# Expert weights loaded behind the last transposes, eleven mask copies as DMAs, and sigmoid pieces spread over four tiles

**Profile.** The page is one execution under the profiler, slowest core; times in us unless marked ns, Lnnn a source line. Parts: engine busy times, 40 slices in busy tenths (PEclk is TensorE's granted clock), DMA queues, the critical chain, the costliest instruction groups (busy, mean ns, idle before and its releaser), DMA issues.

```text
span 674.1 us, 16818 instructions; the slowest of 8 cores (663.8 to 674.1 us)
## 1 busy us (share of the span) xinstructions
PE 631.2 (94%) x6754; PEld 473.2 (70%) x6754; DVE 447.7 (66%) x853; ACT 465.0 (69%) x621; POOL 517.8 (77%) x345
## 2 busy tenths in 40 slices
PE   5899999999999999989998997999999978889997
PEld 4456777767777777767776675787777777757886
DVE  5687666666665665654788755446666777789944
ACT  3697777778777665765876675657776977646633
POOL 6589889889888876886898897769997744758820
PEclk9999999999999999999999999899999999969999
DMA  8689999999999999999999999999999983334000
GB/s 249 190 165 217 216 238 182 225 210 246 227 223 214 206 239 180 169 249 227 232 209 245 206 233 193 233 194 251 239 223 198 225 195 117 74 75 174 2 1 4
DMA packets 370477, 128.04 MB, mean 190 GB/s; under 512 B 354432, under 2 KB 360928, under 8 KB 370016
## 3 DMA queue, kind: packets, MB, share of 16 engines
q1 hardware_dynamic: 358304, 105.20, 83.3%
q10 hardware_dynamic: 12096, 21.77, 12.6%
HBM read 36.43 MB, written 0.11 MB: 54 GB/s over the span
## 4 chain that ended last, share of the span: by engine, by line
PE 51%; DMA 13%; POOL 11%; DVE 9%; issue 8%; SPq 4%; ACT 3%; POOLq 0%; DVEq 0%; ACTq 0%
PE ps L774 17%; PE ps L635 7%; PE ps L637 7%; PE ps L636 6%; DMA W<-work 4%; DMA W<-third_probabilities 4%; DMA W<-W 3%; POOL third_probabilities L583 3%; POOL W L583 3%; PE ps L975 3%; POOL work L583 3%; SPq L426 3%; PE ps L1020 2%; DVE tile_score_maxima L1449 2%; PE ps L953 2%
## 5 line engine op out<-in xcount | busy, mean ns | idle before, releaser
L1449 DVE TENSOR_REDUCE tile_score_maxima<-ps 128x1 f32<-128x1500 f32 x112 | 192.4, 1718 | 144.3 <-PE ps L637 144.3
L774 PE MATMUL ps<-context_rows,W 128*128 128x128 bf16 (+1 forms) x2688 | 251.2, 220 | 11.3 <-DMA W<-work 5.4
L774 PEld LDWEIGHTS ps<-context_rows,W 128*128 128x128 bf16 (+1 forms) x2688 | 211.1, 96 | 19.6 <-issue 10.4
L774 PE MATMUL ps<-context_rows_low,W 128*128 128x128 bf16 x1344 | 165.4, 218 | 0.0
L1134 ACT ACTIVATE work<-ps,minus_maxima 128x1500 f32<-128x1500 f32 x75 | 113.2, 1509 | 67.3 <-DVE minus_maxima L1456 67.3
L583 POOL TENSOR_TENSOR work<-work 128x1500 bf16<-128x1500 f32 x38 | 116.2, 3057 | 31.0 <-ACT work L1144 26.0
L583 POOL TENSOR_TENSOR third_probabilities<-third_probabilities 128x1500 bf16<-128x1500 f32 x37 | 112.4, 3038 | 35.8 <-ACT third_probabilities L1144 32.4
L774 PEld LDWEIGHTS ps<-context_rows_low,W 128*128 128x128 bf16 x1344 | 130.2, 97 | 5.9 <-issue 1.4
L635 PE MATMUL ps<-context_T,queries_outputs 128*128 128x500 bf16 x336 | 128.7, 383 | 1.8 <-DVE rcol L1514 1.6
L583 POOL TENSOR_TENSOR W<-work,x_rows 128x1500 bf16<-128x1500 f32 x37 | 112.7, 3045 | 20.8 <-ACT x_rows L1144 15.1
L637 PE MATMUL ps<-context_T,queries_outputs 128*128 128x500 bf16 x336 | 128.5, 382 | 0.0
(11 more groups left out here) (279 smaller groups left out, 926.5 us busy)
## 6 DMA issues: line engine op xcount, KB each, us to landing
context_rows<-in_ctx_rows ACTq DMA_DIRECT2D x42, 256.0 KB, 4.0
context_T<-in_ctx_T ACTq DMA_DIRECT2D x42, 250.0 KB, 4.3
W<-in_W SPq DMA_DIRECT2D x3, 768.0 KB, 6.0
M_N_split<-in_V SPq DMA_DIRECT2D x1, 2048.0 KB, 8.1
context_rows<-in_ctx_rows SPq DMA_DIRECT2D x6, 256.0 KB, 7.9
context_T<-in_ctx_T SPq DMA_DIRECT2D x6, 250.0 KB, 7.3
queries_outputs<-M_N_split SPq DMA_DIRECT2D x32, 46.9 KB, 2.1
W<-in_W SPq DMA_DIRECT2D x5, 256.0 KB, 5.1
```

Of the source, the lines that this page charges most:

```text
L774: last = pe.matmul(outputs_of(tau), v[0:n, a, c, :], cx_part(b % 2, low, slice(C * c, C * (c + 1)))[0:n], start=a + c + low == 0, stop=a = ...
L1449: dve.tensor_reduce(m_raw[:, tau % 4:tau % 4 + 1], scores_of(tau), mybir.AxisListType.XY, ALU.max, negate=True).then_inc(sem("m_raw"), 1)
```

**Starting point.**

| what | before |
|---|---|
| time, median of 3 runs | 678.55 us (677.26 to 704.35) |
| the profiled execution's own time | 675.84 us |
| its span on the slowest core, on all cores | 674.1 us, 663.8 to 674.1 us |
| mean granted TensorE clock of the cores | 0.987 to 0.992 |
| PE busy | 631.2 us, 94% |
| GpSimd busy | 517.8 us, 77% |
| ScalarE, VectorE busy | 465.0 us, 69%; 447.7 us, 66% |
| SyncE's queue, share of 16 DMA engines | 83.3%, 105.20 MB |
| ScalarE's queue, share of 16 DMA engines | 12.6%, 21.77 MB |
| chain that ended last | PE 51%, DMA 13%, POOL 11%, DVE 9%, issue 8%, SPq 4%, ACT 3% |

**Reference program.**

```python
# x (16, 56, 128), ctx_1024 (16, 1500, 128), mask (1, 1, 56, 1500)
x = x + tanh(g_xattn[0]) * L0_xattn(layernorm(x), ctx, ctx)       # 16 heads of 64, softmax over 1500 keys
x = x + tanh(g_ffn[0])   * L0_ffn(layernorm(x))                   # 8 experts, W1 (8,128,512), W2 (8,512,128)
x = x + tanh(g_xattn[1]) * L1_xattn(layernorm(x), ctx, ctx, mask) # 16 heads of 8, masked softmax
x = x + tanh(g_ffn[1])   * L1_ffn(layernorm(x))                   # 8 gated experts, top 2 per token

def L0_ffn(x):
    S = sigmoid(x @ Wg).T                      # (8, 896)
    G, I = top_k(S, 224)                       # each expert picks its tokens among all 896
    hid = gelu(einsum('ekh,ehf->ekf', x[I], W1) + b1)
    out = (einsum('ekf,efh->ekh', hid, W2) + b2) * G
    return scatter_add(I, out)

def L1_xattn(q, k, v, mask, ...):
    scores = where(mask == 0, -1e9, q_heads @ k_heads.T / sqrt(8))
    return softmax(scores) @ v_heads @ w_o.T
```

**Change tried.** The five early W1 loads leave the tile loop and are issued behind the transposes of tile 111, ahead of the other weight loads. All eleven mask copies of VectorE (four at tiles 109 and 110, one ahead of the own tokens' sigmoid, six behind the gates) become DMAs on SyncE's queue from the mask rows to the slice, 107 x 1500 bf16 each: four for the first batch behind the last weight load, seven for the second when the own rows are turned. The key rows of either batch then wait until all eleven have landed. ScalarE keeps its five. The second group's four sigmoid pieces run at tiles 108, 109, 110 and 111 in place of two each at 108 and 109. ScalarE's first shift is taken ahead of its wait for the last query tiles.

```diff
-             108: (("sigmoid", 1, 0), ("sigmoid", 1, 1)), 109: (("sigmoid", 1, 2), ("sigmoid", 1, 3))}
+             108: (("sigmoid", 1, 0),), 109: (("sigmoid", 1, 1),), 110: (("sigmoid", 1, 2),), 111: (("sigmoid", 1, 3),)}
-W1_EARLY = {52: 0, 59: 1, 66: 2, 73: 3, 80: 7}
+W1_FIRST = (0, 1, 2, 3, 7)
-MASK_BY_VECTOR = {TILES - 3: ((0, 0), (0, 1)), TILES - 2: ((0, 2), (0, 3))}
 MASK_BY_SCALAR = {TILES - 3: ((0, 4), (0, 5), (0, 6), (0, 7), (1, 2))}
-MASK_LAST = tuple((1, j) for j in (0, 1, 3, 4, 5, 6, 7))
+MASK_BY_DMA = ((0, 1, 2, 3), (0, 1, 3, 4, 5, 6, 7))
...
                 sp.dma_start_transpose(turned[tau % RING][:, 1], prob_rows[tau % RING][1]).then_inc(sem(f"turned_lo{tau % RING}"), 16)
-                if tau in W1_EARLY:
-                    sp.wait_ge(sem("fold_lo"), 8)
-                    sp.wait_ge(sem("ob_mm"), 1)
-                    e = W1_EARLY[tau]
-                    sp.dma_start(W1[:, e], W1_d[:, e]).then_inc(sem("ld_W1"), 16)
-
+
+            sp.wait_ge(sem("fold_lo"), 8)
+            sp.wait_ge(sem("ob_mm"), 1)
+            for e in W1_FIRST:
+                sp.dma_start(W1[:, e], W1_d[:, e]).then_inc(sem("ld_W1"), 16)
             sp.wait_ge(sem("pv_mm"), TILES - 2)
             sp.dma_start(W2[:, 0:3], W2_d[:, 0:3]).then_inc(sem("ld_W2a"), 16)
...
             sp.dma_start(W2[:, 6:E], W2_d[:, 6:E]).then_inc(sem("ld_W2c"), 16)
 
+            sp.wait_ge(sem("g_proj"), OWN_PART)
+            sp.wait_ge(sem("shift_ones"), 1)
+            sp.wait_ge(sem("mbias"), 1)
             for b in range(OWN_B):
-                sp.wait_ge(sem(f"ks_mask{b}"), T1)
+                if b:
+                    sp.wait_ge(sem("rows_turned"), 1)
+                for j in MASK_BY_DMA[b]:
+                    sp.dma_start(ks[0:KS_ROWS, b, j], mask_rows[0:KS_ROWS, :]).then_inc(sem("masks_moved"), 16)
+
+            sp.wait_ge(sem("ks_mask"), STEPS1 - sum(map(len, MASK_BY_DMA)))
+            sp.wait_ge(sem("masks_moved"), 16 * sum(map(len, MASK_BY_DMA)))
+            for b in range(OWN_B):
                 sp.wait_ge(sem("kv_lo"), 3 * (b + 1))
...
+            shift(0)
             act.wait_ge(sem("qs_lo"), T1 // 2)
-            shift(0)
...
-                for part in MASK_BY_VECTOR.get(g, ()):
-                    copy_mask(part)
...
             dve.tensor_copy(xn_own, turned_rows(0)).then_inc(sem("g_xn"), 1)
-            copy_mask(MASK_LAST[0])
             group("sigmoid", OWN_GROUP, 0, 1)
...
-            for part in MASK_LAST[1:]:
-                copy_mask(part)
             dve.wait_ge(sem("gate_rows"), 1)
```

More of the change, by code:

```diff
@@ L893, in _ @@
             pe.wait_ge(sem("g_ez"), OWN_GROUP + 1)
-            pe.wait_ge(sem("ld_W1"), 16 * len(W1_EARLY))
+            pe.wait_ge(sem("ld_W1"), 16 * len(W1_FIRST))
             def up0(e):
@@ L1150, in copy_mask @@
                 act.wait_ge(sem("shift_ones"), 1)
-                act.activation(ks[0:KS_ROWS, b, j], mask_rows[0:KS_ROWS, :], ACT.Copy).then_inc(sem(f"ks_mask{b}"), 1)
+                act.activation(ks[0:KS_ROWS, b, j], mask_rows[0:KS_ROWS, :], ACT.Copy).then_inc(sem("ks_mask"), 1)
             def outputs_high(p):
@@ L1501, in alone @@
                     group(part, i, piece)
[L1503 to L1508, removed]
             raw_maxima(0)
```

**Forecast.** It took the attention stage as bound by TensorE, fed by transposes that keep the DMA engines full. Gains of 4 + 0.5 + 0.5 + 0.3, about 5 us, cut to 4 for the slowest core, gave 674.5 us, range 670 to 680.

**Effect.** Run time went up by 16.9%.

The changed kernel takes 792.46 us (790.62 to 793.68), 1.1688 times the kernel before, 95% interval 1.1644 to 1.1731. The forecast was 674.5 us. The profiled execution took 792.37 us, with a span of 790.6 us on its slowest core and 785.3 to 787.8 us on the others.

A forecast was written before the change was run, and what follows sets the result against it.

The forecast's parts named there:

- the added transfers: Between 552 and 575 us, 1.3 MB of weights and 3.5 MB of mask copies; DMA engines idle there, so nothing booked.
- strongest way to be slower: Copies at half the loads' pace push key rows past 587, first scores wait, clock falls: about 684 us; slower by over 2%: 0.03.
- The weight loads: In the attention stage, five 256 KB loads stood in the transposes' queue; taking them out was booked at 4 us.
- The six copies on VectorE: From 573.26 for 6.26 us; without them VectorE would wait for TensorE's gates at 578.9, so 0.5 us at most.
- The sigmoid pieces and the shift: Last two tiles: output buffer released earlier, about 0.5 us; ScalarE's 0.26 us piece off the chain, 0.3 us with handover.
- The price of the clock: TensorE's clock falls in the gap while first scores wait for late key rows; part of the way to about 684 us.

**Why the prediction was wrong.**

**The main cause: eleven copies on one DMA engine.** The prediction put the mask copies down as free. It argued that the DMA engines were idle in that stretch, and that the key rows, issued from 570.8 us on, were wanted only after 587. In the changed kernel the copies ran at 25 GB/s with a DMA share of 0.06. At that rate their 3.53 MB are 141 us; from the issue of the first, behind the weight loads, to the landing of the last it was 148 us. TensorE waited 124.3 us for the first key rows behind them. The first scores started 116.4 us later than before, which is the whole loss of 116.5 us in span. With the copies widened from 107 rows to 112 and nothing else changed, they ran at 258 GB/s and the kernel took 672.4 us; with 111 rows they ran at 75 GB/s and it took 699.2 us. With the copies back on VectorE and the rest of the change kept it took 672.9 us, beside 678.0 us of the kernel before.

**Why one engine.** The copies' share of the 16 DMA engines was 0.06 with 107 rows, 0.19 with 111 and 1.03 with 112, that is 1, 3 and 16 engines; 107 is a prime, 111 is 3 x 37, and 112 is seven rows on each of 16. The Trainium skill, "DMA: Bandwidth & Descriptors", section "Why a DMA increments its semaphore by 16 and not by 1", says that a DMA uses the largest number of engines up to 16 that divides the size of the slowest dimension of both sides, and gives 127 partitions as a case of one engine. These runs agree at all three sizes. Had the row count been held against this rule, a transfer on one engine could have been forecast from the diff.

**The step that failed.** The prediction's sum has no term for the added transfers: it took their bytes (11 x 321 KB) and asked only whether the DMA engines were idle, as if a transfer always had all 16. That term measured 116 us, against the 0 booked. The nearest transfers in the trace, weight loads and key rows, all have row counts that 16 divides (128 and 16), so their rates did not carry over to 107. The prediction did name this road as its strongest way to be slower, copies that hold back the first key row, but priced it at half the pace of the loads and 684 us, and gave 0.03 to any time over 2% slower. The pace was a tenth of that of the same copies in 112 rows.

**One join for all copies made the wait reach so far.** The changed queue waits for all eleven copies before the first key row of either batch. With one engine the four copies of the first batch, 1.28 MB, would alone have needed 51 us at 25 GB/s, and the seven of the second, 2.25 MB, 90 us more. A wait per batch was not tried; by this estimate it would have lessened the loss, not removed it.

**The weight loads: right.** The prediction booked 4 us for taking five 256 KB loads out from between the transposes. Moved alone, they made the kernel 0.6% faster (ratio 0.9939, interval 0.9897 to 0.9981), 4 us of 678 with an interval of 1 to 7. TensorE's idle time from 280 to 440 us went from 3.8 to 10.8 us on the eight cores to 3.1 to 5.1. (The DMA share of the attention stage, which the prediction gives as 1.14 to 1.30, reads 1.07 to 1.30 in stretches from 240 to 540 us; nothing hangs on it.) In the changed kernel, and in the run with the copies back on VectorE, TensorE waited 1.1 us for a weight load in the first expert layer, which the run with the loads moved alone did not show; no term was set down for that. With the copies in 112 rows all the rest of the change stood, and the kernel was 0.75% or 5 us faster than before (ratio 0.9925, interval 0.9887 to 0.9962), where 4 us were forecast.

**The six copies on VectorE: right in the main.** VectorE was busy with them for 6.26 us, of which the chain of the kernel before has four copies and 4.37 us. The prediction gave at most 0.5 us for them, as TensorE hands over the gates only at 578.9 us; by its own rows the copies end at 573.26 + 6.26 = 579.52, so that the bound is 0.6 us. With them gone, VectorE waited 5.6 us for that very matmul. The chain of waits had named VectorE where two engines arrived almost together. And the time agrees: 672.9 us with all copies on VectorE, 672.4 us with all as DMAs of 112 rows.

**The sigmoid pieces and the shift: not resolved.** The prediction booked 0.8 us for the gates' sigmoid pieces spread over four tiles (0.5) and for ScalarE's first shift of the second attention taken ahead of a wait (0.3). The run that had both on top of the moved loads, with the copies on VectorE, gave the same ratio, 0.9939, as the loads alone. The intervals are over 0.8% wide, some 6 us, so this neither confirms nor refutes it.

**The price of the clock did not come up.** The prediction's way to be slower counted a fall of TensorE's clock in the gap. It did fall, to 0.50, that is 1.2 GHz, while TensorE was idle, and stayed there until about 720 us. But from the first scores to the end each of the eight cores took 84.7 to 86.2 us in either kernel. The kernel before has a slow spell of its own there (its granted clock is 0.83 from 580 to 600 us and 0.91 from 600 to 620), which may be why; no run tests it.

**What to carry to other kernels.**

Before moving a copy to a DMA queue, hold the row count of its outermost dimension against 16: pad it to a multiple, as the 112 rows did here (rows that nobody reads, 5% more bytes for ten times the rate). In a profile a transfer on one engine shows as a DMA share near 0.06 at a flat rate, here 25 GB/s, while every compute engine waits. And a wait that joins all copies of a queue passes the slowest one on to whatever stands behind it, so work out when the last lands, not whether the engines have room.

**What the runs showed of the hardware that was not expected.**

- One engine carried 25 GB/s of SBUF-to-SBUF rows of 3,000 B, three carried 75, but sixteen 258 and not 400: 16 GB/s each, at a DMA share of 1.03. Loads of weights in the kernel before reached 387 to 434 GB/s in stretches of 1 us between 555 and 559 us at shares of 0.98 to 1.05, so it is not the number of engines that sets the 258. What does stays open.
- A queue of slow copies holds up its issuer too: the eleven DMAs took 120.79 us to issue on SyncE with 107 rows, 44.19 us with 111 and 9.71 us with 112.
